# First sparse layer's attention: heads of two groups paired, keys projected once for both, products back in f32r with high and low parts

**Trace summary.** How to read it: one execution, slowest core, us unless ns; L and a number is a source line. 1 busy time by engine, 2 the same in 40 slices (tenths; PEclk the granted TensorE clock), 3 DMA queues, 4 the chain that set the end, 5 groups by cost and what they waited for, 6 DMA issues and landing times. The chain is left out here.

```text
span 2512.4 us, 35632 instructions
## 1 busy us (share of the span) xinstructions
PE 2084.8 (83%) x12866; PEld 1427.6 (57%) x12866; DVE 1549.1 (62%) x2880; ACT 1086.3 (43%) x2193; POOL 1075.8 (43%) x1101
## 2 busy tenths in 40 slices
PE   5667769999966999968748888877999988898877
PEld 2333346666745999944514444545777765555445
DVE  6877755545455777757685555544456555556546
ACT  3245636455533544534271355532444434432433
POOL 2776707556647777647352233331223222231000
PEclk8766689999987999989859789888999999989788
DMA  4222210000005555430101000020000000112000
GB/s 146 70 61 61 60 43 20 24 13 12 10 23 186 183 181 180 156 128 1 50 1 39 3 3 3 3 110 0 1 1 1 1 1 2 36 42 107 2 1 17
DMA packets 49869, 124.53 MB, mean 50 GB/s; under 512 B 5632, under 2 KB 18432, under 8 KB 47520
## 3 DMA queue, kind: packets, MB, share of 16 engines
q1 hardware_dynamic: 48160, 118.07, 14.7%
q0 software_dynamic: 1536, 4.20, 0.5%
HBM read 105.07 MB, written 16.12 MB: 48 GB/s over the span
## 5 line engine op out<-in xcount | busy, mean ns | idle before, releaser
L1846 POOL TENSOR_SCALAR l0f_probs<-l0f_probs,l0f_tot 128x128 f32<-128x128 f32 (+1 forms) x256 | 202.6, 809 | 121.9 <-DVE l0f_tot L1793 121.6
L236 PE MATMUL ps<-kb 128*128 128x512 bf16 x524 | 149.7, 432 | 55.9 <-PEq L239 55.9
L3205 POOL TENSOR_TENSOR l2x_probs<-l2x_probs,l2x_rc 128x512 f32<-128x512 f32 x64 | 66.5, 1039 | 256.2 <-DVE l2x_rc L3106 256.2
L1308 DVE TENSOR_REDUCE l2a_a_max<-ps 128x6 f32<-128x768 f32 x128 | 119.5, 954 | 87.3 <-PE ps L1160 86.7
L1364 POOL TENSOR_SCALAR_AFFINE_SELECT l2a_a_probs<-l2a_a_probs 128x256 f32<-128x256 f32 (+1 forms) x192 | 88.3, 484 | 170.3 <-ACT l2a_a_probs L1270 147.9
L2064 PE MATMUL ps<-l0f_xh,l0f_wh 128*128 128x256 f32 x480 | 145.9, 304 | 0.0
L2181 POOL TENSOR_TENSOR l0f_wl<-l0f_raw,l0f_wh 128x1024 fp32r<-128x1024 f32 x60 | 142.1, 2388 | 0.0
L1717 ACT ACTIVATE l0f_probs<-ps,l0f_neg 128x128 f32<-128x128 f32 (+1 forms) x256 | 104.5, 425 | 78.6 <-DVE l0f_neg L1783 78.5
L2065 PE MATMUL ps<-l0f_xl,l0f_wh 128*128 128x256 f32 x480 | 136.0, 283 | 0.0
L2066 PE MATMUL ps<-l0f_xh,l0f_wl 128*128 128x256 f32 x480 | 136.0, 283 | 0.0
L3046 ACT ACTIVATE l2x_probs<-ps,l2x_neg,l2x_rs 128x256 f32<-128x256 f32 x128 | 71.1, 559 | 146.1 <-DVE l2x_neg L3096 146.1
(11 more groups left out here) (722 smaller groups left out, 5786.4 us busy)
## 6 DMA issues: line engine op xcount, KB each, us to landing
l0f_raw<-in_e_l0f SPq DMA_DIRECT2D x60, 512.0 KB, 4.1
l0x_bc<-scratch_bc SPq DMA_DIRECT2D x32, 512.0 KB, 4.8
l0f_raw_d<-in_e_l0f SPq DMA_DIRECT2D x60, 256.0 KB, 3.2
scratch_rows<-zero SPq DMA_DIRECT2D x1, 3840.0 KB, 19.0
l0f_xb<-scratch_rows SPq DMA_DIRECT2D x15, 256.0 KB, 3.0
scratch_results<-l0f_yb SPq DMA_DIRECT2D x15, 256.0 KB, 2.3
l2f_ew<-in_e_l2f SPq DMA_DIRECT2D x8, 384.0 KB, 3.1
l2f_raw<-in_w_l3f SPq DMA_DIRECT2D x1, 2304.0 KB, 10.3
```

What stands on the lines that cost most here:

```text
L236: self.pe.matmul(bank, self.identb, self.kb[:, 0:512], start=True, stop=True)
L1308: dve.tensor_reduce(M[:, 2 * half:2 * half + 2, j, :], src.rearrange("p a (c n) -> p a c n", c=NB_), AX.X, ALU.max).then_inc(*unit_max.tick())
L1846: last = pool.tensor_scalar(pr[:, u % 4, a, r], pr[:, u % 4, a, r], tot[:, u % 4, qt, a:a + 1], None, ALU.mult)
```

**Old kernel.**

| what | value |
|---|---|
| measured time, median of 3 | 2517.75 us |
| profiled execution, its own time | 2513.59 us |
| profiled execution, span | 2512.4 us |
| TensorE busy over the span | 2084.8 us (83%) |
| VectorE, ScalarE, GpSimd busy | 62%, 43%, 43% |
| GpSimd's scaling of weights (L1846), mean of one | 957 ns at 256 columns, 662 ns at 128; two of each a unit |
| transfer of a group's output weights, issue to landing | 2.6 us, 256 KB |
| first and last projection (L1633) | 368.6 and 668.2 us |
| first and last product back (L1691) | 411.8 and 724.6 us |

**Task.**

```python
def attention(h, wq, wk, wv, wo):              # NH, NKV, D = 32, 8, 64
    q = (h @ wq).reshape(b, s, NH, D).transpose(0, 2, 1, 3)
    k = (h @ wk).reshape(b, s, NKV, D).transpose(0, 2, 1, 3)
    v = (h @ wv).reshape(b, s, NKV, D).transpose(0, 2, 1, 3)
    k = jnp.repeat(k, GROUPS, axis=1)          # GROUPS = 4
    v = jnp.repeat(v, GROUPS, axis=1)
    scores = jnp.einsum('bhqd,bhkd->bhqk', q, k) / jnp.sqrt(jnp.float32(D))
    scores = jnp.where(causal, scores, jnp.finfo(scores.dtype).min)
    attn = jax.nn.softmax(scores, axis=-1)
    out = jnp.einsum('bhqk,bhkd->bhqd', attn, v)
    return out.transpose(0, 2, 1, 3).reshape(b, s, NH * D) @ wo
h = x + attention(rmsnorm(x, ln1_w), wq, wk, wv, wo)
return h + moe(rmsnorm(h, ln2_w), gate_w, w1, w2, w3)
```

**Patch.** A group now holds two query heads of each of two key heads. Groups 2m and 2m+1 share their two keys, which are projected with group 2m alone: the two halves of the key tile are the two key heads instead of one head twice. Odd groups lose their two key pieces (steps 2 and 5 of 8) and load a smaller slab. The product with the values takes head a's values in half a. The products back have both factors split: ScalarE writes the high part of a unit's output in f32r, VectorE subtracts it from the bank for the low part, ScalarE and GpSimd do the same for the output weights of a group, and TensorE makes three f32r products where it made one in f32. The output buffer has two places instead of three, and a bank with a unit's output is free after VectorE's subtraction, no longer after ScalarE's copy.

```diff
@@ packing of the weights
-            g[f + "wq"].reshape(2, P, 8, 256).transpose(2, 1, 0, 3).reshape(8, P, 512),
-            np.tile(g[f + "wk"].reshape(2, P, 8, 1, 64), (1, 1, 1, 2, 1)).transpose(2, 1, 0, 3, 4).reshape(8, P, 256),
+            g[f + "wq"].reshape(2, P, 4, 2, 2, 2, 64).transpose(2, 4, 1, 0, 5, 3, 6).reshape(8, P, 512),
+            np.repeat(g[f + "wk"].reshape(2, P, 4, 128).transpose(2, 1, 0, 3).reshape(4, P, 256), 2, 0),
@@ which pieces a group has, and when a bank is free
-        return [(g, i)] if g < NG and (i < 6 or g % 2 == 0) else []
+        return [(g, i)] if g < NG and (i in (0, 1, 3, 4) or g % 2 == 0) else []
...
         if kind == "V":
-            return taken(a + 1)
+            return o_lo(a + 1)
@@ buffers
-        oT, pr, pT = sb("oT", [P, 3, 2, S]), sb("probs", [P, 4, 2, 384]), sb("probsT", [P, 2, 2, 384])
+        oh, ol = sb("oT_h", [P, 2, 2, S], F32R), sb("oT_l", [P, 2, 2, S], F32R)
+        owh, owl = sb("out_wh", [P, 2, 512], F32R), sb("out_wl", [P, 2, 512], F32R)
@@ TensorE: score
-                    pe.matmul(bank[:, 0:P], qT[r, z, p, t0:t0 + P], kT[r, z, t0:t0 + P], start=True, stop=False)
+                    pe.matmul(bank[:, 0:P], qT[r, z, p, t0:t0 + P], kT[r, g // 2 % 2, t0:t0 + P], start=True, stop=False)
@@ TensorE: weigh
-                        last = pe.matmul(bank[64 * a:64 * a + 64, kt * P:S], vt[:, g // 2 % 2, 2 * b + kt, g % 2 * hd:(g % 2 + 1) * hd], pT[:, u % 2, a, kt * S:kt * S + S - kt * P],
+                        last = pe.matmul(bank[64 * a:64 * a + 64, kt * P:S], vt[:, g // 2 % 2, 2 * b + kt, a * hd:(a + 1) * hd], pT[:, u % 2, a, kt * S:kt * S + S - kt * P],
@@ TensorE: project_back
-                    pe.wait_ge(*out_in[g % 2](g // 2 + 1))
-                pe.wait_ge(*taken(8 * g + 2 * i + 2))
+                    pe.wait_ge(*ow_lo(g + 1))
+                pe.wait_ge(*o_lo(8 * g + 2 * i + 2))
                 pe.wait_ge(*ring_free("O", g, i))
                 for t in range(2):
-                    for c in range(2):
-                        last = pe.matmul(bank[:, t * D:(t + 1) * D], oT[:, (4 * g + i) % 3, c, t * P:(t + 1) * P], out_w[:, g % 2, c * D:(c + 1) * D],
-                                         start=c == 0, stop=c == 1)
+                    for j, (o, w, c) in enumerate([(o, w, c) for c in range(2) for o, w in ((oh, owh), (oh, owl), (ol, owh))]):
+                        last = pe.matmul(bank[:, t * D:(t + 1) * D], o[:, (4 * g + i) % 2, c, t * P:(t + 1) * P], w[:, g % 2, c * D:(c + 1) * D],
+                                         start=j == 0, stop=j == 5)
@@ ScalarE: take_out, and the new high_out
-                if p == 0 and u >= 6:
-                    act.wait_ge(*out_ps(u // 2 - 2))
-                act.copy(oT[:, u // 2 % 3, p, :], ring("V", u, 0)[:, 0:S]).then_inc(*taken.tick())
+                if p == 0 and u >= 4:
+                    act.wait_ge(*out_ps(u // 2 - 1))
+                act.copy(oh[:, u // 2 % 2, p, :], ring("V", u, 0)[:, 0:S]).then_inc(*taken.tick())
+
+            def high_out(g):
+                act.wait_ge(*out_in[g % 2](g // 2 + 1))
+                if g >= 2:
+                    act.wait_ge(*out_ps(4 * (g - 1)))
+                act.copy(owh[:, g % 2, :], out_w[:, g % 2, :]).then_inc(*ow_hi.tick())
...
             for n in STEPS:
+                if n % 8 == 6 and n // 8 + 1 < NG:
+                    high_out(n // 8 + 1)
@@ VectorE: the new low_out, after take_turned and ahead of the scan's work
+            def low_out(u):
+                dve.wait_ge(*taken(u + 1))
+                dve.tensor_tensor(ol[:, u // 2 % 2, u % 2, :], ring("V", u, 0)[:, 0:S], oh[:, u // 2 % 2, u % 2, :].bitcast(F32), ALU.subtract).then_inc(*o_lo.tick())
...
                     take_turned(n - 3)
+                if 0 <= n - 4 < N:
+                    low_out(n - 4)
                 scan.dve_step(n, ring("P", n, 0) if scan.uses(n) else None)
@@ GpSimd: low_out_weights
+            def low_out_weights(g):
+                pool.wait_ge(*ow_hi(g + 1))
+                pool.tensor_tensor(owl[:, g % 2, :], out_w[:, g % 2, :], owh[:, g % 2, :].bitcast(F32), ALU.subtract).then_inc(*ow_lo.tick())
...
                 if u % 8 == 4 and u // 8 + 2 < NG:
                     low(u // 8 + 2)
+                if u % 8 == 6 and u // 8 + 1 < NG:
+                    low_out_weights(u // 8 + 1)
                 pool.wait_ge(*inverse(u + 1))
@@ SyncE: load_slab
-                n = 768 if g % 2 else 1024
+                n = 512 if g % 2 else 1024
```

More of the change, by code:

```diff
@@ L136, in pack_inputs @@
         "g_l0f": np.ascontiguousarray(np.concatenate([
-            g[f + "wq"].reshape(2, P, 8, 256).transpose(2, 1, 0, 3).reshape(8, P, 512),
-            np.tile(g[f + "wk"].reshape(2, P, 8, 1, 64), (1, 1, 1, 2, 1)).transpose(2, 1, 0, 3, 4).reshape(8, P, 256),
+            g[f + "wq"].reshape(2, P, 4, 2, 2, 2, 64).transpose(2, 4, 1, 0, 5, 3, 6).reshape(8, P, 512),
+            np.repeat(g[f + "wk"].reshape(2, P, 4, 128).transpose(2, 1, 0, 3).reshape(4, P, 256), 2, 0),
             np.repeat(g[f + "wv"].reshape(2, P, 4, 128).transpose(2, 1, 0, 3).reshape(4, P, 256), 2, 0),
-            g[f + "wo"].reshape(8, 2, P, 256).transpose(0, 2, 1, 3).reshape(8, P, 512)], 2)),
+            g[f + "wo"].reshape(4, 2, 2, 2, 64, 256).transpose(0, 2, 1, 4, 3, 5).reshape(8, P, 512)], 2)),
         "e_l0f": np.ascontiguousarray(np.concatenate([
@@ L1561, in l0f_attention @@
     turned, t_act, t_dve = k.sig("stack_turned"), k.sig("stack_act"), k.sig("stack_dve")
+    o_lo, ow_hi, ow_lo = k.sig("head_lo"), k.sig("head_hi"), k.sig("spread")
     product, taken, out_ps, added, vc = k.sig("product"), k.sig("out_copied"), k.sig("out_ps"), k.sig("added"), k.sig("v")
@@ L1568, in a_of @@
         g, i = n // 8 + 1, n % 8
-        return [(g, i)] if g < NG and (i < 6 or g % 2 == 0) else []
+        return [(g, i)] if g < NG and (i in (0, 1, 3, 4) or g % 2 == 0) else []
     def nth(g, i):
-        return 7 * g + g % 2 + i + 1
+        return 12 * (g // 2) + (8 + i + 1 - i // 3 if g % 2 else i + 1)
     def all_of(g):
-        return nth(g, 5 if g % 2 else 7)
+        return nth(g, 4 if g % 2 else 7)
     def o_of(n):
@@ L1604, in ring_free @@
             return v_sb(a + i - 5)
-        return k_sb(2 * a + i // 3 + 1) if i % 3 == 2 else q_sb(4 * a + i // 3 * 2 + i % 3 + 1)
+        return k_sb(a + i // 3 + 1) if i % 3 == 2 else q_sb(4 * a + i // 3 * 2 + i % 3 + 1)
     with ExitStack() as cx:
@@ L1612, in l0f_attention @@
         qT, kT, vt = sb("qT", [P, 2, 2, TOK]), sb("kT", [P, 2, TOK]), sb("v", [P, 2, NT, 2 * hd])
-        oT, pr, pT = sb("oT", [P, 3, 2, S]), sb("probs", [P, 4, 2, 384]), sb("probsT", [P, 2, 2, 384])
+        oh, ol = sb("oT_h", [P, 2, 2, S], F32R), sb("oT_l", [P, 2, 2, S], F32R)
+        owh, owl = sb("out_wh", [P, 2, 512], F32R), sb("out_wl", [P, 2, 512], F32R)
+        pr, pT = sb("probs", [P, 4, 2, 384]), sb("probsT", [P, 2, 2, 384])
         scan.prepare(cx)
@@ L1645, in score @@
                     pe.wait_ge(*q_sb(4 * g + 4))
-                    pe.wait_ge(*k_sb(2 * g + 2))
+                    pe.wait_ge(*k_sb(2 * (g // 2) + 2))
                 if u >= 2:
@@ L1650, in score @@
                 for r, bank in halves:
-                    pe.matmul(bank[:, 0:P], qT[r, z, p, t0:t0 + P], kT[r, z, t0:t0 + P], start=True, stop=False)
+                    pe.matmul(bank[:, 0:P], qT[r, z, p, t0:t0 + P], kT[r, g // 2 % 2, t0:t0 + P], start=True, stop=False)
                 for r, bank in halves:
-                    pe.matmul(bank[:, P:P + S], qT[r, z, p, t0 + P:t0 + S], kT[r, z, t0:t0 + S], start=False, stop=False)
+                    pe.matmul(bank[:, P:P + S], qT[r, z, p, t0 + P:t0 + S], kT[r, g // 2 % 2, t0:t0 + S], start=False, stop=False)
                 for i, (unit, mask) in enumerate(((k.identb, k.mask_qk), (k.ident_swap, k.mask_swap))):
@@ L1749, in high @@
                     act.wait_ge(*proj(all_of(g - 2)))
-                act.copy(wh[:, g % 2, :], slab[:, g % 2, 0:768]).then_inc(*w_hi.tick())
+                n = 512 if g % 2 else 768
+                act.copy(wh[:, g % 2, 0:n], slab[:, g % 2, 0:n]).then_inc(*w_hi.tick())
             for hf in range(2):
@@ L1786, in take_k @@
                 dve.wait_ge(*proj(nth(g, i)))
-                if g >= 2:
-                    dve.wait_ge(*scored(8 * (g - 1)))
-                dve.tensor_copy(kT[:, g % 2, i // 3 * HALF:(i // 3 + 1) * HALF], ring("A", g, i)).then_inc(*k_sb.tick())
+                if g >= 4:
+                    dve.wait_ge(*scored(8 * (g - 2)))
+                dve.tensor_copy(kT[:, g // 2 % 2, i // 3 * HALF:(i // 3 + 1) * HALF], ring("A", g, i)).then_inc(*k_sb.tick())
             def invert(u):
@@ L1833, in low @@
                 pool.wait_ge(*w_hi(g + 1))
-                pool.tensor_tensor(wl[:, g % 2, :], slab[:, g % 2, 0:768], wh[:, g % 2, :].bitcast(F32), ALU.subtract).then_inc(*w_lo.tick())
+                n = 512 if g % 2 else 768
```

(5 more changed lines are left out.)

**Effect.** The edit cost 0.89% of the run time.

The changed kernel took 2541.41 us (median of four, 2538.11 to 2544.49) beside 2516.66 us of the kernel before in the same runs; ratio 1.0089, 95% interval 1.0065 to 1.0113. The profiled execution took 2542.51 us, its span is 2541.3 us.

A forecast was written before the change was run, and what follows sets the result against it. The prediction took TensorE to bound the stretch: 23 us less work, minus 11 us for waits and VectorE's subtraction, gains 12 us. It forecast 2506 us, between 2494 and 2516; faster 0.76, within 0.2% 0.14, slower 0.10.

The forecast's parts named there:

- TensorE bounds the stretch: From 368 to about 727 us TensorE sets the time: busy 76.19 of 80 us from 440 to 520 us, clock 1.00.
- Keys projected once, 11 us less on TensorE: Odd groups project no keys: 8 units of six products, 48 x 0.23 = 11 us less on TensorE.
- The feared loss in steps without a projection: Steps without a projection: TensorE waits ahead of transposes, GpSimd's scalings take 3.2 against about 2.7 us; 5 us taken off.
- Products back in f32r, 12 us less on TensorE: Products back: 256 f32 passes, 58 us, become 384 f32r products of 256 columns, 46 us; 12 us less.
- TensorE's share of the sum: Products back and key projections together take 23 us less of TensorE's time, before deductions for waits.
- VectorE's subtraction, set at 2 us: Behind ScalarE's last copy, ahead of VectorE's scan work and sum, it delays a bank now and then: 2 us.
- The strongest way to a slower kernel: VectorE-ScalarE ring of about 5 us outlasts TensorE's step by 0.5 us in 64 steps: 2527 us; slower 0.10.
- ScalarE's wait for the output weights, set at 4 us: Weights asked for when the group before last is done take 2.6 us to land; six times perhaps 0.7 us.

**Why the prediction was wrong.**

**The main cause.** The kernel became slower because VectorE's subtraction of the output's low part waits, in 62 of 64 units, for a copy that ScalarE makes last in a step, behind the exponentials, while those exponentials wait for maxima that VectorE computes behind the subtraction before. That closes a circle between two engines that before the change were busy 46 and 38 of 80 us. With the subtraction left out and TensorE's products unchanged in number and shape, the kernel took 2500.41 us instead of 2541.41. The wait alone, without any work, put into a kernel with f32 products and keys projected once, raised it from 2508.47 to 2528.57 us. Moving the subtraction behind the scan's work and the sum, with no other edit, lowered 2541.41 to 2517.6 us. The stops that the circle forces on TensorE then cost a second time: its clock fell behind them, and the same instructions took longer.

Single steps (from the start of one unit's scores to the next) and the stage (from the first unit's scores to the last's: 325.29 us before, 351.24 after) come from one profiled execution of each kernel.

**TensorE bounds the stretch.** It was right before the change (76.19 of 80 us busy from 440 to 520 us), and was assumed to hold after it. That is the step that failed. After the change TensorE was busy 65.83 of the same 80 us, and stood still, 2.12 us for instance ahead of the transposes of a step, because the transposes before had not been taken out of their banks. Taking work from the busiest engine was counted; the length of the shortest circle through the others was not held against the step.

**Keys projected once, 11 us less on TensorE.** About right: alone, with the products back in f32 as before, it gave 9.3 us in the stage (325.29 to 315.98) and 2508.47 us in all, ratio 0.9967. A step with its key piece gone went from 4.13 to 2.68 us. The feared loss in steps without a projection, set at 5 us for the whole change, was less than 2 us here.

**Products back in f32r, 12 us less on TensorE.** The direction was right, the size was not: a step with one lasts 5.74 instead of 6.04 us where nothing else holds it, 0.30 us in each of 32, 9.6 us, of which 28, 8.4 us, lie in the stage. There 7.0 us were seen (315.98 to 308.97 us, keys once in both, the subtraction left out of the second). The gain was predicted from distances of starts, 8 x 0.23 against 12 x 0.12 us. But the twelve have gaps at their ends: from the first to the scores behind the last it is 1.63 us, not 1.44, against 1.92 us before (changed kernel, at full clock):

```profile
612.14 0.39 PE L1694 MATMUL ps<-l0f_out_wh,l0f_oT_h 128*128 128x256 f32 x1
612.36 0.28 PE L1694 MATMUL ps<-l0f_out_wl,l0f_oT_h 128*128 128x256 f32 x1
...
613.56 0.28 PE L1694 MATMUL ps<-l0f_out_wh,l0f_oT_l 128*128 128x256 f32 x1
613.77 0.49 PE L1654 MATMUL ps<-l0f_kT,l0f_qT 64*128 64x128 f32 x4
```

The Trainium skill, "FP8 and Floating Point Precision", section "TensorE Precision Notes", gives true FP32 four passes through the array; the trace has it as two matmul instructions of 256 columns 0.23 us apart each, about four of the 0.12 us that one f32r product of that width takes, which agrees.

So TensorE's share of the sum, 23 us less with 9 us taken off for waits, was nearly good: 2500.41 us without the subtraction is a ratio of 0.9932, 17 us below the kernel before.

**VectorE's subtraction, set at 2 us "in the scan's steps".** This is the term that broke the sum. It cost 2541.41 - 2500.41 = 41 us. Its own 0.42 us in 64 units are 27 us of VectorE's time, but VectorE had 34 of 80 us free. The wait by itself, without the work, cost 20 us in the kernel with f32 products. The scan's work and the sum inside the circle are worth 24 us, by the move behind them; the two numbers come from different kernels and are not to be added. Even in the better place the subtraction kept costing 2517.6 - 2500.41 = 17 us. There it still stands ahead of the next maxima, and it releases the bank later; how those 17 us split between order and bank no run here tells.

**The strongest way to a slower kernel was named and given one chance in ten.** It described this circle: exponentials, copies, subtraction, sum and maxima, about 5 us a turn, and 2527 us. The turn is 4.84 us in one step with a light piece of scan work. What it left out is the scan's work inside the circle: from exponentials to exponentials the turn took 628.08 - 621.05 = 7.03 us with two scan operations, which held VectorE from 623.78 to 626.83 us. The loss is therefore uneven. Beside the kernel without the subtraction, the 22 steps in which VectorE has scan work are together 31.1 us longer and the other 41 are 11.2 us longer; one of those, step 57 near the end, took 5.16 us in both, after 5.46 before the change. It also left out the clock, below. Low busy shares, such as VectorE's and ScalarE's before the change, do not speak to a circle.

**ScalarE's wait for the output weights, set at 4 us.** It shows, 13.8 us in five waits, but in the changed kernel it cost nothing that the times can tell: with the split of the weights moved off the transfer the kernel took 2539.46 us, its ratio of 1.0115 (1.0077 to 1.0153) overlapping 1.0089 (1.0065 to 1.0113). Where the subtraction is left out it can be estimated. The 15 steps of the stage at place 6 or 7 of a group (counted from 0), where the weights are split, took 0.81 us more than with f32 products and no split, although seven f32r products back should have taken 2.1 us off. So the split with its wait cost about 3 us, an estimate, close to the 4.

**The clock, not thought of.** From 520 to 560 us the granted clock was 0.79, where it was 1.00 before the change. It fell twice. The first time TensorE had stood still 4.10 us before 519.36; in the products that followed the starts are 0.21 us apart, the lower of the two levels (1.2 GHz), instead of 0.12 at the upper (2.4 GHz) (timeline of TensorE, changed kernel):

```profile
519.36 0.36 PE L1694 MATMUL ps<-l0f_out_wh,l0f_oT_h 128*128 128x256 f32 x1 [4.10 <-DVE l1x_y L613]
519.55 0.28 PE L1694 MATMUL ps<-l0f_out_wl,l0f_oT_h 128*128 128x256 f32 x1
519.67 0.37 PE L1694 MATMUL ps<-l0f_out_wh,l0f_oT_l 128*128 128x256 f32 x1
519.84 0.42 PE L1694 MATMUL ps<-l0f_out_wh,l0f_oT_h 128*128 128x256 f32 x1
520.06 0.42 PE L1694 MATMUL ps<-l0f_out_wl,l0f_oT_h 128*128 128x256 f32 x1
520.27 0.41 PE L1694 MATMUL ps<-l0f_out_wh,l0f_oT_l 128*128 128x256 f32 x1
```

The first line also shows how the circle reaches TensorE: the bank was occupied by a projection of the scan, which VectorE empties (L613) only after its subtraction. The second fall is in step 27 (540.56 to 555.65 us), after a stop of 1.70 us for a bank of the same kind, and it makes this the longest step of all: VectorE is busy only 3.90 of 15.09 us in it, and TensorE 11.71 us at a clock of 0.60. In the kernel with the split of the weights moved, the same step took 11.53 us at 0.92. The stop and the step in the changed kernel:

```profile
543.41 0.65 PE L1636 MATMUL ps<-l0f_xTh,l0f_slab_h 128*128 128x512 f32 x1 [1.70 <-DVE l1x_xp L626]
540.56:555.65 15.09, 11.71 (x48) 7.44 (x46) 3.90 (x9) 5.25 (x20) 5.42 (x8) 0.60 0.01 1
```

The step with the split moved:

```profile
541.15:552.68 11.53, 7.83 (x48) 5.37 (x46) 3.90 (x9) 5.03 (x20) 6.66 (x9) 0.92 0.01 1
```

The low clock is a consequence: without the subtraction it is 1.00 in the same stretch. What it cost can be estimated from the stage. There TensorE ran 2265 instructions with the subtraction and without it; they kept it busy 308.20 and 291.01 us, at a mean clock of 0.94 and 0.99. So of the 42.3 us by which the stage is longer (351.24 against 308.97 us) about 17 are the same work done more slowly, and 25 are TensorE standing idle. The same comparison for the wait alone gives 4.5 of 21.0 us (305.43 against 300.90 us busy).

**What to carry to other kernels.**

Before an operation is put into an engine's queue, look at what stands behind it there, and follow each of its waits round: if the engine waited for also waits for something behind it, the circle's length is a floor for the step, however idle both engines look. Count in it all other work that stands between, here the scan's. A wait belongs where its event has long happened, and independent work goes ahead of it. When work is split into a high and a low part, the low part is a second dependent operation on a bank, so it also lengthens the time that the bank is held.

**What was not expected of the hardware.**

A wait with no work behind it, put into VectorE's queue, which before the change was busy 46 of 80 us, cost 20 us of 2508 (2508.47 to 2528.57 us). And in the changed kernel TensorE's idle time showed a second time as a lower clock: 0.60 and 0.50 through whole steps, with f32r products of 256 columns starting 0.21 us apart instead of 0.12, and about 17 us more for the same instructions.
